# Latent products paired in odd steps, and the absorbs, output transposes and rope weights at other steps, in a fused latent-attention kernel

### Which function is being tuned?

```python
xn = layernorm(x)
q = (rms_norm(xn @ wq_a.T) * q_norm_w) @ wq_b.T          # 32 heads x (128 nope + 64 rope)
q_nope, q_pe = q[..., :128], rope(q[..., 128:])
kv_c, k_pe = split(xn @ wkv_a.T)                         # latent 64, rope 64
kv_up = (rms_norm(kv_c) * kv_norm_w) @ wkv_b.T           # 32 heads x (128 nope + 128 value)
scores = (q_nope . k_nope + q_pe . rope(k_pe)) * scale, causal
out = softmax(scores) @ v @ wo.T
g = silu(xn @ W_base.T + b_base + lora(xn, top 2 of 8 experts))
return x + out * g
```

### What was edited?

Tiles' latent products are issued two at a time in odd steps (tiles n-5 and n-4 in step n), where before each step had those of one tile. The output transposes stand at step 6 of 8 instead of 5. The absorb of pair p+2 stands at step 12 of the 16 steps of pair p, where before the absorb of pair p+1 stood at step 0 of pair p; with it ScalarE's and GpSimd's rope weights move, and GpSimd's wait for them stands one unit earlier. Output projections and merges get other steps, and weight loads are issued five steps behind a filler instead of three.

```diff
--- before.py
+++ after.py
@@ -58,6 +58,7 @@
 GV = 2
 LEAD, LAG = 3, 4
 PIECES = 4
+LOAD_LAG = 5
 NB = 4
 CONSTS = 8
 
@@ -73,13 +74,15 @@
 
 def fillers(it, s):
 
-    pair, uu, qt = it * GP + s // 16, (s % 16) // 4, s % 4
+    pair, qt = it * GP + s // 16, s % 4
     out = []
-    if uu == 0 and qt == 0 and pair + 1 < NP:
-        out.append(("A", pair + 1))
+    if it == 0 and s == 0:
+        out.append(("A", 1))
+    if s % 16 == 12 and pair + 2 < NP:
+        out.append(("A", pair + 2))
     if qt == 3 and UPI * it + s // 4 + AHEAD < NU:
         out.append(("q", UPI * it + s // 4 + AHEAD))
-    if s % 8 == 5 and OPI * it + s // 8 >= 1:
+    if s % 8 == 6 and OPI * it + s // 8 >= 1:
         out.append(("OT", OPI * it + s // 8 - 1))
     if s in (4, 6) and it == 0:
         out.append(("HT", s // 2 - 2))
@@ -94,8 +97,8 @@
 
 AHEAD = 4
 FFN_STEPS = [8, 9, 10, 12, 14, 17, 18, 20]
-OUT_STEPS = [1, 4, 8, 10, 12, 14, 18, 20]
-M_STEPS = [24, 26]
+OUT_STEPS = [1, 4, 8, 9, 10, 13, 17, 20]
+M_STEPS = [21, 24]
 SWAP = [i ^ 1 for i in range(32)]
 START = [("A", 0), ("q", 0), ("q", 1), ("q", 2), ("q", 3)]
 
@@ -330,7 +333,7 @@
                     if kind == "q":
                         swap(p)
                 for j in range(PIECES):
-                    g = n - 3 - j
+                    g = n - LOAD_LAG - j
                     for kind, p in fillers(g // SPI, g % SPI) if g >= 0 else ():
                         if kind in ("A", "M") and p + 2 < NP:
                             if j == 0:
@@ -554,7 +557,8 @@
                     scores(it, n + LEAD)
                 for kind, i in fillers(k, s):
                     fill[kind](it, i)
-                if n >= LAG:
+                if n % 2 and n > LAG:
+                    times_latents(it, n - LAG - 1)
                     times_latents(it, n - LAG)
 
 
@@ -777,8 +781,8 @@
                 i = u % AHEAD
 
                 pool.wait_ge(s_ql, W(it, u, UPI))
-                if u % 4 == 3 and u // 4 + 1 < NP:
-                    pool.wait_ge(s_wr, W(it, (u + 1) // 4 + 1, GP))
+                if u % 4 == 2 and u // 4 + 1 < NP:
+                    pool.wait_ge(s_wr, W(it, u // 4 + 2, GP))
                 pool.wait_ge(s_sw[i], W(it, 32 * (u // AHEAD), 32 * UPI // AHEAD))
                 pool.tensor_tensor(q32[i][KL:P, :], q32[i][KL:P, :], CQ[KL:P, :], ALU.mult)
                 pool.tensor_tensor(qs[i][KL:P, :], qs[i][KL:P, :], SQ[KL:P, :], ALU.mult).then_inc(s_qv, 1)
```

### What did one profiled run look like?

How to read it: one execution, slowest core, us unless ns; L and a number is a source line. 1 busy time by engine, 2 the same in 40 slices (tenths; PEclk the granted TensorE clock), 3 DMA queues, 4 the chain that set the end, 5 groups by cost and what they waited for, 6 DMA issues and landing times. The chain is left out here.

```text
span 548.1 us, 12394 instructions
## 1 busy us (share of the span) xinstructions
PE 491.7 (90%) x3984; PEld 383.7 (70%) x3984; DVE 408.9 (75%) x1222; ACT 338.0 (62%) x793; POOL 369.5 (67%) x318
## 2 busy tenths in 40 slices
PE   4878989997999989998999999999999999899755
PEld 3766766766887668767776777678767876777533
DVE  5997785478677867787777777777787778688875
ACT  3542374467666866686668667866776667676710
POOL 0645756457767778777867786778677867677174
PEclk9999999999999999999999999999999999999977
DMA  8640076368866886588757876786678756976763
GB/s 289 195 121 1 2 120 135 62 114 171 162 121 122 167 177 136 119 167 178 137 123 169 174 137 127 154 188 138 125 156 192 140 115 130 181 123 106 111 206 120
DMA packets 197681, 76.91 MB, mean 140 GB/s; under 512 B 172816, under 2 KB 189840, under 8 KB 197520
## 3 DMA queue, kind: packets, MB, share of 16 engines
q1 hardware_dynamic: 197216, 75.54, 65.7%
q10 hardware_dynamic: 432, 1.00, 0.5%
HBM read 24.60 MB, written 2.10 MB: 49 GB/s over the span
## 5 line engine op out<-in xcount | busy, mean ns | idle before, releaser
L1052 DVE CUSTOM_DVE_ANT_0 bank<-bank,mask 128x128 f32<-128x128 f32 (+3 forms) x256 | 126.7, 495 | 99.9 <-PE bank L506 99.7
L670 ACT ACTIVATE bank<-bank,nmax 128x128 f32<-128x128 f32 (+3 forms) x256 | 128.7, 503 | 53.6 <-DVE nmax L1052 52.2
L809 POOL TENSOR_TENSOR ql<-q,qh 128x512 fp32r<-128x512 f32 x64 | 82.3, 1285 | 87.7 <-ACT qh L664 87.6
L1060 DVE SCALAR_TENSOR_TENSOR probsHL<-bank,probsHL 128x128 f16<-128x128 f32 (+3 forms) x256 | 124.0, 484 | 4.4 <-ACT probsHL L679 3.5
L520 PEld LDWEIGHTS bank<-ch,probsT 128*128 128x128 f16 x1280 | 76.0, 98 | 67.6 <-issue 41.0
L520 PE MATMUL bank<-ch,probsT 128*128 128x65 f16 x1280 | 102.4, 195 | 13.3 <-DMA probsT<-probsHL 13.1
L679 ACT ACTIVATE probsHL<-bank 128x128 f16<-128x128 f32 (+3 forms) x256 | 112.8, 441 | 0.0
L506 PE MATMUL bank<-kTh,qh 128*128 128x128 f32 (+3 forms) x256 | 101.2, 395 | 6.2 <-DVE probsHL L1060 4.6
L783 POOL TENSOR_TENSOR q<-q,CQ 64x512 f32<-64x512 f32 x60 | 77.3, 1289 | 27.7 <-DMA qs<-q 22.9
L644 ACT ACTIVATE q<-bank 128x512 f32<-128x512 f32 x60 | 36.0, 600 | 87.4 <-PE bank L425 87.3
L520 PE MATMUL bank<-cl,probsT 128*128 128x65 f16 x640 | 85.5, 193 | 0.0
(11 more groups left out here) (125 smaller groups left out, 882.4 us busy)
## 6 DMA issues: line engine op xcount, KB each, us to landing
Wbuf<-in_wp SPq DMA_DIRECT2D x64, 144.0 KB, 3.1
qs<-q SPq DMA_DIRECT2D x120, 64.0 KB, 2.4
Wbuf<-in_wp SPq DMA_DIRECT2D x64, 112.0 KB, 2.7
xin<-in_x SPq DMA_DIRECT2D x8, 256.0 KB, 5.1
probsT<-probsHL SPq DMA_TRANSPOSE x128, 4.0
Wbuf<-in_x SPq DMA_DIRECT2D x1, 2048.0 KB, 9.9
out<-acc SPq DMA_DIRECT2D x8, 256.0 KB, 2.0
Wbuf<-in_wb SPq DMA_DIRECT2D x1, 1024.0 KB, 8.6
```

The costliest lines, as they stand in the source:

```text
L670: act.activation(sBank[n % 4][:, 0:w], sBank[n % 4][:, 0:w], ACT.Exp, bias=nmax[:, n % 8:n % 8 + 1], scale=-1.0).then_inc(s_exp, 1)
L809: pool.tensor_tensor(ql[u % 4][:, :], q32[u % AHEAD][:, :], qh[u % 4][:, :].bitcast(f32), ALU.subtract)\
L1052: dve.tensor_tensor_reduce(sBank[n % 4][:, 0:w], sBank[n % 4][:, 0:w], mask[:, S - w:S], 1.0, -MASKED, ALU.add, ALU.min, nmax[:, n % 8:n % ...
L1060: dve.scalar_tensor_tensor(out=dst[:, f + w:f + 2 * w], in0=sBank[n % 4][:, 0:w], scalar=PS, in1=dst[:, f:f + w], op0=ALU.mult, op1=ALU.su ...
```

### How long did it take before?

| | us |
|---|---|
| median of 3 runs | 549.54 (547.78 to 549.59) |
| the profiled execution: its time | 549.92 |
| the profiled execution: its span | 548.1 |
| TensorE matmuls busy | 491.7 (90%) |
| VectorE busy | 408.9 (75%) |
| GpSimd busy | 369.5 (67%) |
| ScalarE busy | 338.0 (62%) |
| mean granted TensorE clock | 0.982 of full speed |

### What was predicted before the run?

TensorE was taken to set the pace, with only its stalls to win: 25 us of 38.4 won, 8 and 2 taken back for new waits, 15 us less than 549.5, so 535 us, 526 to 546 in 8 cases of 10.

### Faster or slower?

Faster: a run takes 0.77% less time than it did.

The kernel after takes 544.75 us (median of 6 runs, 543.61 to 545.89) against 549.19 us before: a ratio of 0.9923, 95% interval [0.9905, 0.9941]. It is faster by 0.8%, 4.4 us; the profiled execution has a span 6.3 us shorter.

A forecast was written before the change was run, and what follows sets the result against it.

The forecast's parts named there:

- the wait for VectorE's low probabilities: TensorE's wait around bare steps 25 and 26, 8.2 us before, expected to double, so 8 us taken back.
- no matmul is added or removed: TensorE's matmul work stays the same, so only its stalls can be won.
- TensorE sets the pace in the steps: In a middle 64 us TensorE's matmuls are busy 61.42, VectorE 48.54, GpSimd 49.60; the latter two have some 14 us slack.
- its strongest rival: In bare steps the chain from scores to low probabilities limits: 10 us more waits meet 5 won, 554 us; no separate chance.
- Pairing ends the wait for transposed probabilities: Before weight loads, 25.9 us in 31 stalls; pairing gives the even tile one more step, so most stalls end.
- moving the latent products hardly matters for the scores: Latent products are short, so moving them in the steps hardly changes the spacing of the scores; no size given.
- the weight loads keep the last 4.5 us alive: Weight loads in the same in-order queue as the transposes keep some of the transposed-probabilities wait; no size given.
- The output transposes' wait for the normalisation goes: Output transposes waited 8.3 us in 8 stalls for the normalisation of one step before; one step later it is done.
- The wait for rope weights goes: Queries' 4.2 us wait for GpSimd's rope weights goes, the absorb standing seven steps ahead of the first query instead of three.
- Together 38.4 us lie on TensorE's path: Sum of the waits for transposed probabilities, normalisation and rope weights; about two thirds, 25 us, counted as won.
- A merge's drain, some 0.3 us in each iteration: With a merge at 21, the query at 23 waits for its drain: 0.3 us in each of eight iterations, 2 us.

### Why was the prediction right in direction and wrong in size?

The prediction was 535 us in a range of 526 to 546, the measured time 544.75; the forecast gain was 15 us (25 won from three waits, 10 taken back for new ones), the measured one 4.4. The step that failed is what was taken back. The main cause of the small gain: TensorE's stalls changed their name. The waits that the change was to end really end (transposed probabilities 13.1 to 1.8 us in front of matmuls, normalised outputs 8.3 to 1.1, rope weights 1.4 to none), and the wait for VectorE's low probabilities, which free the four score banks, was to double and more than tripled: 8.2 to 27.4 us in front of weight loads, the rows that the forecast was made in, and 4.6 to 15.7 in front of matmuls.

How much of this is time can't be read from either kind of row (below). An estimate that can be added up takes the distance from the start of each matmul to the start of the next, less the short distance of the same two kinds of matmul where no wait is listed (the tenth percentile over all eight traces; for two kinds that hardly ever follow each other without a wait, that of the first and any other kind). Where a wait is listed in front of the second matmul or its weight load, the excess is what the wait cost. From the first scores to the end of the profiled executions, in us:

| TensorE's waits, from starts | before | after | forecast |
|---|---|---|---|
| transposed probabilities | 16.4 | 2.8 | |
| normalised outputs | 9.7 | 1.3 | |
| rope weights | 2.8 | 0.0 | these three: 25 less |
| low probabilities | 9.1 | 26.6 | 8 more |
| drains of merges, at queries | 0.0 | 2.8 | 2 more |
| drains of projections and transposed outputs | 2.8 | 10.7 | none |
| other waits | 4.0 | 3.3 | none |
| all waits | 44.8 | 47.5 | 15 less |
| all else | 444.6 | 437.5 | none |

So 24.7 us were won, as forecast, and all of it was given back: 17.5 instead of 8 to the low probabilities, 2.8 instead of 2 to the merges' drains, and 7.9 to other drains that the sum had at nothing. The kernel is faster all the same because TensorE's own pace, which the prediction left as it was ("no matmul is added or removed"), took 7.1 us less. That the direction came out right is in part luck.

That this comes for the most part from the pairing is shown by kernels that differ in nothing else. For the six steady iterations (from the scores of tile 32 to those of tile 224), and TensorE's busy time in the whole profile, in us:

| kernel | paired | six iterations | waits, from starts | rest | TensorE busy |
|---|---|---|---|---|---|
| before | no | 336.5 | 23.8 | 312.7 | 491.7 |
| before, output transposes at step 6 | no | 343.6 | 32.3 | 311.4 | 492.8 |
| after without pairing | no | 335.9 | 25.2 | 310.7 | 490.1 |
| before with pairing | yes | 334.7 | 28.3 | 306.4 | 482.9 |
| after | yes | 329.8 | 24.6 | 305.3 | 486.7 |
| after, merges at 24 and 26 | yes | 326.8 | 22.1 | 304.6 | 485.3 |
| after, absorbs back at step 0 | yes | 341.7 | 36.6 | 305.2 | 486.6 |
| the same merges, output transposes at 5 | yes | 336.1 | 30.5 | 305.6 | 486.2 |

Pairing put into the kernel before takes 6.3 us off the rest, and taken out of the kernel after it puts 5.5 us back. One place where it does so is the scores themselves. Scores of 128 keys, first in the kernel before, right behind latent products, then in the kernel after, right behind an output projection:

```profile
...
170.82 0.19 PE L520 MATMUL bank<-ch,probsT 128*128 128x65 f16 x1
170.85 0.30 PE L506 MATMUL bank<-kTh,qh 128*128 128x128 f32 x1
170.99 0.27 PE L506 MATMUL bank<-kTl,qh 128*128 128x128 f32 x1
171.10 0.28 PE L506 MATMUL bank<-kTh,ql 128*128 128x128 f32 x1
```

```profile
...
222.03 0.40 PE L456 MATMUL bank<-Mh,OTl 128*128 128x512 f32 x1
222.26 0.22 PE L509 MATMUL bank<-kTh,qh 128*128 128x128 f32 x1
222.32 0.28 PE L509 MATMUL bank<-kTl,qh 128*128 128x128 f32 x1
222.43 0.28 PE L509 MATMUL bank<-kTh,ql 128*128 128x128 f32 x1
```

From the first start to the third it is 0.25 us in the one and 0.17 in the other. In the six iterations all scores together take 75.9 us from first to third start before and 71.2 with pairing alone, 75.3 without pairing in the kernel after and 73.0 with it. Where else the pairing saves time was not worked out.

The direct test of the main cause is its most expensive place. With the two merges moved from steps 21 and 24 to 24 and 26, so that one fills the bare step 26, the low probabilities cost 15.6 us in the six iterations instead of 18.6, the merges' drains nothing instead of 2.4, and the transposed probabilities 4.5 instead of 1.3. The kernel took 538.5 us beside 547.3 for the kernel before, a ratio of 0.985 instead of 0.992.

Point by point:

- "TensorE sets the pace in the steps" was right only on average. In the middle 64 us it was busy for 61.4 and still is, but the light stretches are set by the chain of scores, row maximum, exponential, high and low probabilities. The scores of tile 30 start 1.72 us after those of tile 29 whether a 1.08 us merge stands between them or not. The prediction had this as its strongest rival, that stalls only change their name in the bare steps. Its mechanism is what the runs show; its time of 554 us is not, since it had only 5 us won, and the shorter pace of the pairing was in neither.
- Pairing ends the wait for transposed probabilities: right. The stalls in front of weight loads fell from 25.9 to 4.5 us, and with pairing taken out of the change they were 27.1. That moving the latent products hardly matters for the scores was wrong twice: an even step with no filler now has the scores alone, and scores that don't follow latent products are themselves shorter. Whether the weight loads keep the last 4.5 us alive was not tried, and neither was their later issue by itself.
- The output transposes' wait for the normalisation goes: right, 8.3 to 1.1 us. It had a condition that the prediction did not see: put at step 6 in the old table of steps, they share step 14 with a projection, the query at 15 waits for their drain (10.1 us) and the kernel takes 559.9 us.
- The wait for rope weights goes: right, but it was far more important than its 4.2 us of before. With pairing alone it rose from 1.4 to 10.1 us in front of matmuls, and that kernel was only 0.3% faster than before; with the absorbs put back at step 0 in the kernel after it was 12.3 us and the kernel took 556.4 us. A wait of 1.4 us became one of ten when TensorE came to it sooner.
- "Together 38.4 us lie on TensorE's path", of which two thirds were counted as won: two errors that cancel. 25.9 and 4.2 of it were read from weight loads, and such a row counts time that TensorE does not lose. From starts the three waits cost 28.8 us, and most of it, 24.7, was won. Timeline of the kernel before, an output projection followed by latent products:

```profile
...
303.02 0.39 PE L453 MATMUL bank<-Ml,OTh 128*128 128x512 f32 x1
...
303.26 0.39 PE L453 MATMUL bank<-Mh,OTl 128*128 128x512 f32 x1
303.48 0.10 PEld L520 LDWEIGHTS bank<-ch,probsT 128*128 128x128 f16 x1 [0.27 <-issue]
303.49 0.20 PE L520 MATMUL bank<-ch,probsT 128*128 128x65 f16 x1
```

The weight load has 0.27 us of idle time in front of it, and yet its matmul starts 0.23 us after the matmul before it, much the same distance as between the two projection matmuls (303.02 to 303.26). So each stall read on such a weight load holds up to about 0.27 us that is no loss; 31 stalls hold some 8 us of it (an estimate from these rows). Under the profile of the kernel before the load's row is called the better measure of a stall. The runs show that neither row is: in the six iterations before, the transposed probabilities cost 9.1 us from starts, with 15.8 in the load rows and 7.2 in the matmul rows, but after, the low probabilities cost 18.6, with 19.3 in the load rows and 10.3 in the matmul rows. The Trainium skill, Perfetto Trace Analysis, "Summary: the profiler window per engine type", states that a TensorE record ends at an estimated time; that fits matmul records that overlap here, 0.39 us long and 0.23 us apart.
- "A merge's drain, some 0.3 us in each iteration": the place was right. It was 2.4 us in six iterations from starts, 0.4 in each.
- The first iteration was left out of the sum and is 2.2 us longer. Most of it is the output transposes at step 14. In this iteration that step still has a feed-forward filler, which the change did not move, so the query at step 15 waits 1.3 us for VectorE's drain of the transposes. From the scores of tile 18 to those of tile 19 it is 2.15 us before and 4.28 after. With the output transposes at step 6 alone this distance is 3.70, 1.55 more than before, and the first 32 tiles take 67.40 us, 1.56 more; with the merges moved and the output transposes back at 5 it is 2.75, and the first 32 take 65.10. Moving the feed-forward filler too was not tried.
- The end was left out as well: from the last scores on it is 35.2 us before and 36.5 after. The last output transposes but one stand a step later, and the projections there wait 5.9 us for VectorE's drain of transposed outputs where it was 2.4; but other waits in this stretch are shorter by as much, and what makes the 1.3 us stays open.

The parts are not additive. Pairing alone gained 0.3%, all the rest alone lost 1.4%, and together they gain 0.8%. Each takes away the wait that the other runs into.

### What carries over to other kernels?

Where an engine is 95% busy in the stretch and its stalls have several causes, the waits in its list are not a sum to collect: each removed wait lets the engine run on to the next late producer, and a wait of 1.4 us can turn out to be worth ten. Size a removed stall by the distance from matmul start to matmul start, not by the idle time in front of a load or a matmul, then ask for each step how late the next producer would be, in particular in steps without a filler, where the ring of score banks sets the time. And when side work is to be placed, put it where the engine waits anyway: one merge moved into such a gap was worth nearly as much as the whole change: it took the ratio from 0.992 to 0.985. And an order of work can be worth time by itself: count how often TensorE goes from one kind of product to another, and not only how long it waits.

### What did the runs show of the hardware?

The idle time in front of a 16-bit weight load that follows a 32-bit matmul need not delay its matmul: in the timeline above 0.27 us of idle stands beside starts 0.23 us apart. The kernel before has 144 idle times of this kind, put down to "issue", 43.3 us in all, and in 128 of them the matmul starts at most 0.24 us after the one before it; the kernel after has 93 with 29.4 us, 82 of them so. They stand in the list of idle times and cost next to nothing.

Scores of 128 keys, three 32-bit matmuls, take 0.255 us from first to third start right behind the 16-bit latent products (mean of 48 in the kernel before, 0.253 to 0.257), and 0.170 right behind an output projection or other scores (29 in the kernel after, 0.168 to 0.172). No run shows what makes the difference; behind an absorb it was 0.256 as well (12).
